# Skip term of a state-space block made on GpSimd and transposed into the sum, one convolution tap on VectorE, new order tables

## The chip, the cores and the metric

The kernel runs on one core of a Trainium2 chip. That core has five engines, each with its own in-order queue: TensorE (PE; its weight loads are listed apart as PEld), VectorE (DVE), ScalarE (ACT), GpSimd (POOL) and SyncE (SP, which only starts transfers here). The engines meet through semaphores: an instruction can wait until a semaphore has reached a count, and adds to one when it is done. The metric is the time of one execution on the device in microseconds (us), lower is better.

## The reference, cut to what matters

The input is four sequences of 2048 rows of 256 numbers. Two blocks follow each other, each with a layer norm ahead of it and one behind it. The first is a state-space block:

```python
xz = einsum('bld,ed->ble', x, in_proj_w);  xr, z = split(xz, 2)      # 512 channels each
xc = silu(conv(xr, conv_w) + conv_b)                                 # causal, 4 taps, each channel alone
dt_in, Bm, Cm = split(einsum('bld,ed->ble', xc, x_proj_w), [16, 32])
dt = softplus(einsum('blr,dr->bld', dt_in, dt_proj_w) + dt_proj_b)
dA  = exp(dt[..., None] * A)                                         # 16 states per channel
dBx = dt[..., None] * Bm[:, :, None, :] * xc[..., None]
h = dA_t * h + dBx_t;   y = einsum('bds,bs->bd', h, C_t)             # over time
y = ys + xc * D                                                      # the skip term
y = y * silu(z);  out = einsum('bld,ed->ble', y, out_proj_w)
```

The second sends each row through one of eight matrices of 256 by 256, chosen by the row's position: `y = x @ W[e].T + b[e]`.

## The kernel before, in words

**Stages.** A prologue loads the weights, sorts the positions by matrix (the routing) and makes chunk 0 ready. Then come 16 chunks of 512 rows (four to a sequence), and at the end 23 tiles of 128 positions by four batches, which do the second block.

**A chunk.** A chunk is 64 units, n = 0 to 63. Unit n is state group g = n // 4 and channel block d = n % 4. For each unit ScalarE makes `dA` (`decay`, four units ahead) and a quarter of the next group's `v` (`scale_u`); TensorE turns `v` by four 128x128 transposes into `bx`, which has two PSUM buffers (`turn_v`); VectorE runs the scan, `hb = dA * hb + bx` (`scan`). After the four scans of a group GpSimd saves the last column (`save`) and multiplies the group by C (`times_c`, one instruction on 128x2048). LAG units behind its own `turn_v`, TensorE adds the group into the four PSUM banks `y`, by transposes that accumulate (`sum_states`, four to a unit). `hb` has room for four groups.

**The skip term.** TensorE makes it by plain float32 products: `skip(c, m)` multiplies `xc` with four diagonal matrices `skip_diag` that hold D, 16 products of 128x128 a chunk; these open the sums in `y`, before the first `sum_states` of the chunk. `skip(c, m)` waits until VectorE has copied bank m of the last chunk out (`out_y`, at the units of `Y_OUT`).

**The convolution.** For each channel block TensorE makes four float32 products of 128x128 by 128x512, one a tap, with diagonal matrices `conv_diag`, in one of the two PSUM banks `turn` (job C, four pieces). ScalarE then makes `xc` and a tanh from the bank (L681, L682), VectorE multiplies them (L1115).

**The order.** Everything else of a chunk is a job with a place written in tables by unit: `PIECES` (TensorE), `DVE_OUT`, `Y_OUT`, `STATS` (VectorE), `ACT_OUT`, `APPLY` (ScalarE), `POOL_AT` (GpSimd, by group). Jobs share the two `turn` banks in the order of `CYCLE`, and a job waits until the one before it in its bank has been read. A job's number of chunks ahead or behind stands beside it: a chunk's units carry the convolution, projections and softplus of the next chunk and the gate and output projection of the last.

**The tiles.** GpSimd copies a tile's row numbers (`set_row`), gathers four tiles ahead, and scatters the four batches of a finished tile. TensorE makes per batch two products with the chosen matrix and one of a single row, `ones_row` with the bias (L1078, L1080), and between batches the transposes of the next tile (L1065). VectorE and ScalarE do the norms.

Of the kernel before, what the change touches and what calls it, by code (L numbers as in the profile page):

```python
# [43 lines left out]
CYCLE = ["C0", "C1", "C2", "C3", "Y0", "Y1", "XP", "Y2", "BT", "D0", "D1", "D2", "D3", "Y3", "O0", "O1", "T0", "T1",  # L44
         "Z0", "Z1", "Z2", "Z3", "X0", "X1", "X2", "U0", "X3", "U1", "U2", "U3"]
# [14 lines left out]
N_PIECES = {"T": 1, "X": 2, "C": 4, "P": 4, "B": 1, "D": 1, "Y": 1, "O": 4, "Z": 2, "U": 1}  # L60
# [13 lines left out]
Y_OUT = {  # L74
    10: (0, 1, 2), 13: (3,)}
ACT_OUT = {
# [12 lines left out]
POOL_AT = {"x1_0": 4, "x1_1": 4, "halo": 3, "log_0": 9, "log_1": 9, "u_0": 9, "u_1": 9, "root": 12, "scale": 13,  # L89
           "weight": 13, "bias": 15}  # L90
AGGR_AT, SP_EXP, SP_LOG = 51, 32, 35
# [5 lines left out]
def bank_of(job):  # L97
    return CYCLE.index(job) % NTURN


def jobs_in_order():

    order = [(f"T{h}", 0) for h in range(NM)] + [(f"X{d}", 0) for d in range(ND)]
    order += [(f"C{d}", 0) for d in range(ND)] + [("XP", 0), ("BT", 0)]
    order += [(f"T{h}", 1) for h in range(NM)] + [(f"X{d}", 1) for d in range(ND)] + [("C0", 1)]
    for c in range(NCH):
        for n in sorted(PIECES):
            order += [(job, c + ahead) for job, i, ahead in PIECES[n] if i == 0 and 0 <= c + ahead < NCH]
    return order


def befores():

    held, found = {}, {}
    for job, k in jobs_in_order():
        found[job, k] = held.get(bank_of(job))
        held[bank_of(job)] = job, k
    return found
# [4 lines left out]
LAST_IN = [[(job, k) for job, k in jobs_in_order() if bank_of(job) == i][-1] for i in range(NTURN)]  # L123
# [10 lines left out]
def sandwich(nc, x, params_in, in_w, xp_w, dt_w, out_w, ln_w, ln_b, code, sigs, route_in, rows_in, norow_in,  # L134
# [9 lines left out]
    with ExitStack() as ctx:  # L144
# [15 lines left out]
        conv_diag = sb("conv_diag", [P, ND, KC, P])  # L160
        skip_diag = sb("skip_diag", [P, ND, P])
# [130 lines left out]
        halo_set = sem("halo_set")  # L292
        sp_exp = sem("sp_exp")
# [8 lines left out]
        hc_done = sem("hc_done")  # L302
        skip_done = sem("skip_done")
# [45 lines left out]
        N_SET = ND * KC + ND + 2  # L349
# [20 lines left out]
        def bank(job, k):  # L370
# [5 lines left out]
            return turn[bank_of(job)]  # L376
# [111 lines left out]
        def _(pool):  # L488
# [64 lines left out]

            def save(c, g):
# [14 lines left out]

# [84 lines left out]
            for k in range(GATHER_AHEAD):  # L654
                set_row(k, 0, k)
# [820 lines left out]
```

## Time and profile before

| what | value |
|---|---|
| median of three runs | 2121.95 us (2117.84 to 2127.59) |
| the profiled execution | 2115.32 us, its span 2113.5 us |
| busy: PE, DVE, ACT, POOL | 94%, 82%, 84%, 79% of the span |
| weight loads (PEld) | 70% |
| chunks | from about 70 to 1872 us, about 113 us each inside |
| tiles | from about 1897 us to the end |

Busy time is the union of an engine's instructions. An instruction on ScalarE or VectorE can overlap the end of the one before it, so its cost in a full queue is the distance from its start to the next start, which is shorter than its duration. A float32 product shows as two rows of TensorE, a transpose as one. Where an engine waited, the row says how long and which instruction released it.

### The profile page before, as it was taken

To read this page: it belongs to the slowest core of one execution; us is meant where nothing else is said; L and a number is where in the kernel's file an instruction comes from. 1 tells how busy PE (TensorE), PEld (TensorE's weight loads), DVE (VectorE), ACT (ScalarE), POOL (GpSimd) and SP (SyncE) were. 2 spreads that over 40 slices of the span, in tenths; PEclk is the share of its full clock that TensorE was granted. 3 is DMA by queue.
4 is the path that set the end of the run, shared out by engine and by line. 5 is a ranking of instruction groups with operands and counts; after the bars stand their busy time and mean duration, and the time that the engine had idled before them with its cause. 6 is when DMAs were issued, how large, how long until landed. Compare 5 with 4: busy or idle time off the path is not lost. (4 is left out here: it accounts for less than half of the span.)

```text
span 2113.5 us, 37780 instructions
## 1 busy us (share of the span) xinstructions
PE 1982.9 (94%) x12100; PEld 1471.7 (70%) x12101; DVE 1730.7 (82%) x2461; ACT 1774.6 (84%) x2880; POOL 1677.4 (79%) x945
## 2 busy tenths in 40 slices
PE   7889999999999999999999999999999997958997
PEld 4567777777777777777777777777777776745654
DVE  5788888888888888888888888988888888865665
ACT  2898889989999998989999989998998888745664
POOL 0498797969798888878897969798888889773766
PEclk9999999999999999999999999999999999988998
DMA  2111111121112121021212111212111021312221
GB/s 86 42 45 46 41 43 46 40 61 46 61 41 66 46 61 43 29 76 36 71 41 68 39 62 42 65 41 66 42 61 38 28 66 36 120 57 67 98 98 47
DMA packets 75871, 116.78 MB, mean 55 GB/s; under 512 B 12901, under 2 KB 38001, under 8 KB 75393
## 3 DMA queue, kind: packets, MB, share of 16 engines
q1 hardware_dynamic: 67442, 97.61, 14.6%
q0 software_dynamic: 8240, 16.81, 2.4%
q8 instruction: 99, 1.62, 0.3%
q14 instruction: 90, 0.74, 0.1%
HBM read 100.72 MB, written 20.99 MB: 58 GB/s over the span
## 5 line engine op out<-in xcount | busy, mean ns | idle before, releaser
L565 POOL TENSOR_TENSOR hb<-hb,cc 128x2048 f32<-128x2048 f32 x255 | 1159.7, 4551 | 88.7 <-DVE hb L1160 55.4
L1160 DVE TENSOR_TENSOR_SCAN hb<-dA,state,bx 128x512 f32<-128x512 f32 x768 | 952.6, 1268 | 157.0 <-PE bx L942 152.5
L723 ACT ACTIVATE dA<-dt,neg_a 128x512 f32<-128x512 f32 x1024 | 733.0, 716 | 75.4 <-DVE hb L1160 67.9
L732 ACT ACTIVATE v<-uT,bT 128x512 f32<-128x512 f32 x1020 | 724.8, 711 | 0.0
L942 PEld LDWEIGHTS bx<-params,v 128*128 128x128 f32 x4096 | 477.5, 142 | 319.8 <-issue 176.3
L942 PE MATMUL bx<-params,v 128*128 128x128 f32 x4096 | 624.6, 277 | 44.5 <-ACT v L732 23.7
L957 PE MATMUL y<-params,hb 128*128 128x128 f32 x4080 | 594.7, 274 | 22.8 <-POOL hb L565 22.8
L957 PEld LDWEIGHTS y<-params,hb 128*128 128x128 f32 x4080 | 476.2, 142 | 27.3 <-POOL hb L565 27.3
L1160 DVE TENSOR_TENSOR_SCAN hb<-dA,bx 128x512 f32<-128x512 f32 x256 | 303.8, 1210 | 67.3 <-PE bx L942 63.2
L893 PE MATMUL turn<-xr,conv_diag 128*128 128x512 f32 x512 | 245.9, 599 | 0.9 <-issue 0.8
L558 POOL COPY state<-hb 128x4 f32<-128x4 f32 x192 | 36.2, 189 | 169.2 <-DVE hb L1160 169.1
L648 POOL DMA_INDIRECT out<-dt,row x92 | 91.6, 996 | 68.9 <-DVE dt L1387 44.4
L888 PE MATMUL turn<-xnT,w_in 128*128 128x512 f32 x256 | 131.8, 615 | 4.1 <-DVE xr L1130 3.2
L893 PEld LDWEIGHTS turn<-xr,conv_diag 128*128 128x128 f32 x512 | 85.8, 191 | 62.7 <-issue 51.8
L911 PE MATMUL turn<-xnT,w_in 128*128 128x512 f32 x256 | 122.2, 600 | 0.0
L923 PE MATMUL turn<-w_out,yg 128*128 128x256 f32 x480 | 118.5, 380 | 0.0
L681 ACT ACTIVATE xc<-turn,cb_half 128x512 f32<-128x512 f32 x64 | 43.4, 678 | 63.1 <-PE turn L893 63.0
L923 PEld LDWEIGHTS turn<-w_out,yg 128*128 128x128 f32 x480 | 84.3, 191 | 7.7
L529 POOL TENSOR_TENSOR spt<-dt,xc 128x512 f32<-128x512 f32 x60 | 74.7, 1275 | 0.0
L523 POOL TENSOR_TENSOR dt<-dt,spt 128x512 f32<-128x512 f32 x60 | 74.6, 1273 | 0.0
L696 ACT ACTIVATE zs<-turn 128x512 f32<-128x512 f32 x64 | 37.6, 592 | 37.5 <-PE turn L911 36.4
L949 PE MATMUL y<-skip_diag,xc 128*128 128x128 f32 x512 | 68.2, 276 | 0.0
(170 smaller groups left out, 2137.5 us busy)
## 6 DMA issues: line engine op xcount, KB each, us to landing
cc<-c_scratch SPq DMA_DIRECT2D x256, 256.0 KB, 3.2
xf<-in_x SPq DMA_DIRECT2D x17, 512.0 KB, 4.0
xb<-in_x SPq DMA_DIRECT2D x15, 512.0 KB, 4.9
x_rows<-ob SPq DMA_DIRECT2D x15, 512.0 KB, 3.2
xc<-in_ffn_w SPq DMA_DIRECT2D x1, 2048.0 KB
out<-dt,row POOLq DMA_INDIRECT x92, 2.4
w_in<-in_in_w SPq DMA_DIRECT2D x1, 1024.0 KB, 7.8
w_out<-in_out_w SPq DMA_DIRECT2D x1, 512.0 KB, 5.4
```

Of the source, the lines that this page charges most:

```text
L529: nc.gpsimd.tensor_tensor(u[:, d, :], dt[k % 2][:, d, :], xc[k % 2][:, d, :], ALU.mult).then_inc(u_done, 1)
L565: nc.gpsimd.tensor_tensor(hb[:, g % HB], hb[:, g % HB], cc[:, j % NCC:j % NCC + 1, :].broadcast_to([P, ND, T]), ALU.mult).then_inc(hc_done, 1)
L648: nc.gpsimd.indirect_dma_start(out=out_rows, out_offset=bass.IndirectOffsetOnAxis(ap=row[i][:], axis=0), in_=go[i % 3][:, DM * b:DM * (b + ...
L723: nc.scalar.activation(dA[:, unit % NDA, :], dt[c % 2][:, d, :], ACT.Exp, scale=neg_a[:, d, g:g + 1]).then_inc(da_done, 1)
L732: nc.scalar.activation(v[j % NV][:, m, :], uT[:, m, :], ACT.Copy, scale=bT[k % 2][:, m, s:s + 1]).then_inc(v_done, 1)
L888: last = nc.tensor.matmul(dst[:], w_in[:, i, P * d:P * (d + 1)], xnT[k % NX][:, i, :], start=(i == 0), stop=end)
L893: last = nc.tensor.matmul(dst[:], conv_diag[:, d, i, :], xr[:, d, i:i + T], start=(i == 0), stop=end)
L911: last = nc.tensor.matmul(dst[:], w_in[:, i, col:col + P], xnT[k % NX][:, i, :], start=(i == 0), stop=end)
L923: nc.tensor.matmul(o, yg[:, b, P * m:P * (m + 1)], w_out[:, b, :], start=(b == 0), stop=False)
L942: last = nc.tensor.transpose(bx[unit % 2][:, P * m:P * (m + 1)], v[j % NV][:, m, P * d:P * (d + 1)], eye[:])
L957: last = nc.tensor.matmul(y[m][:, P * d:P * (d + 1)], hb[:, g % HB, d, P * m:P * (m + 1)], eye[:], start=False, stop=(n == UNITS - 1), is_ ...
L1160: nc.vector.tensor_tensor_scan(hb[:, g % HB, n % ND, :], dA[:, unit % NDA, :], bx[unit % 2][:], state[:, n:n + 1] if c % PER else 0.0, ALU ...
```

## The change

1. **Skip term.** GpSimd makes `xd = xc * D` for each channel block, one instruction on 128x512 (`skip_term`, buffers `xd0` and `xd1`), and TensorE adds it into `y` by 16 transposes a chunk. `skip(c, d)` now goes by channel block, writes all four banks of `y`, and waits for `out_y` of all four.
2. **Convolution.** Tap 0 goes to VectorE (job K): `turn = xr * w0 + turn`, in place in PSUM, between the three products that are left and ScalarE. The halo copy waits for the taps.
3. **Tables.** `CYCLE` and all tables are written anew; LAG is 12 instead of 10.
4. **Waits.** Those that an earlier wait of the same queue covers are left out.
5. **Bias.** In a tile one product of 128x512 per two batches opens their sum, ahead of the matrices.
6. **Row numbers.** `set_row` is written at the end of a tile for the tile after the next gather.

```diff
-        conv_diag = sb("conv_diag", [P, ND, KC, P])
-        skip_diag = sb("skip_diag", [P, ND, P])
+        conv_diag = sb("conv_diag", [P, ND, KC - 1, P])
+        xd = [sb(f"xd{i}", [P, T]) for i in range(2)]
...
+            def skip_term(c, d):
+                pool.wait_ge(xc_done, ND * c + d + 1)
+                wait(pool, skip_done, ND * c + d - 1)
+                nc.gpsimd.tensor_scalar(xd[d % 2][:], xc[c % 2][:, d, :], dsk[:, d:d + 1], 1.0, ALU.mult,
+                                        ALU.mult).then_inc(xd_done, 1)
...
-                    last = nc.tensor.matmul(dst[:], conv_diag[:, d, i, :], xr[:, d, i:i + T], start=(i == 0), stop=end)
+                    last = nc.tensor.matmul(dst[:], conv_diag[:, d, i, :], xr[:, d, i + 1:i + 1 + T], start=(i == 0),
+                                            stop=end)
...
-            def skip(c, m):
-                wait(pe, y_out, NT * (c - 1) + m + 1)
-                for d in range(ND):
-                    last = nc.tensor.matmul(y[m][:, P * d:P * (d + 1)], xc[c % 2][:, d, P * m:P * (m + 1)],
-                                            skip_diag[:, d, :], start=(d == 0), stop=False)
+            def skip(c, d):
+                wait(pe, y_out, NT * c)
+                pe.wait_ge(xd_done, ND * c + d + 1)
+                for m in range(NT):
+                    last = nc.tensor.matmul(y[m][:, P * d:P * (d + 1)], xd[d % 2][:, P * m:P * (m + 1)], eye[:],
+                                            start=(d == 0), stop=False, is_transpose=True)
                 last.then_inc(skip_done, 1)
...
-                act.wait_ge(dt_done, ND * c + d + 1)
+                if g == 0:
+                    act.wait_ge(dt_done, ND * c + d + 1)
...
-                for b in range(BATCH):
-                    o = po[i % 2][b // 2][:, DM * (b % 2):DM * (b % 2 + 1)]
-                    for h in range(NM):
-                        nc.tensor.matmul(o, gT[i % 2][:, h, P * b:P * (b + 1)], w_ffn[:, bass.ds(e, 1), h, :],
-                                         start=(h == 0), stop=False)
-                    last = nc.tensor.matmul(o, ones_row, b_ffn[:, bass.ds(e, 1), :], start=False, stop=True)
...
+                for pair in range(2):
+                    both = po[i % 2][pair][:, :].rearrange("p (b o) -> p b o", b=2)
+                    nc.tensor.matmul(both, ones_row, b_ffn[:, bass.ds(e, 1), :].broadcast_to([1, 2, DM]), start=True,
+                                     stop=False)
+                    for b in (2 * pair, 2 * pair + 1):
+                        for h in range(NM):
+                            last = nc.tensor.matmul(both[:, b % 2, :], gT[i % 2][:, h, P * b:P * (b + 1)],
+                                                    w_ffn[:, bass.ds(e, 1), h, :], start=False,
+                                                    stop=(b % 2 == 1 and h == NM - 1))
...
+                if what == "K":
+                    dve.wait_ge(filled["C"], count(job, k))
+                    nc.vector.scalar_tensor_tensor(src[:], xr[:, d, 0:T], cw[:, d, 0:1], src[:], ALU.mult,
+                                                   ALU.add).then_inc(tapped, 1)
+                    return
```

Of the tables these lines change what stands around the skip term:

```diff
-SKIP = {
-    11: 0, 12: 1, 13: 2, 14: 3}
-SUM_LATE = {
-    15: (0, 1, 2, 3, 4), 17: (5, 6, 7, 8), 20: (9, 10), 21: (11,)}
-LAG = 10
+    12: 0, 13: 1, 14: 2, 15: 3}
+    15: (0, 1), 16: (2, 3, 4), 17: (5,)}
+LAG = 12
-    10: (0, 1, 2), 13: (3,)}
+    11: (0, 1, 2, 3)}
-POOL_AT = {"x1_0": 4, "x1_1": 4, "halo": 3, "log_0": 9, "log_1": 9, "u_0": 9, "u_1": 9, "root": 12, "scale": 13,
-           "weight": 13, "bias": 15}
+POOL_AT = {"x1_0": 1, "x1_1": 3, "halo": 7, "log_0": 9, "log_1": 9, "u_0": 9, "u_1": 9, "root": 12, "scale": 12,
+           "weight": 12, "bias": 13, "xd_0": 1, "xd_1": 2, "xd_2": 2, "xd_3": 2}
```

TensorE around the skip term of a chunk, before (turn is a convolution or other job, bx is `turn_v`, skip_diag the skip term, hb `sum_states`):

```order
L942 MATMUL bx<-params,v 128x128 x8
L949 MATMUL y<-skip_diag,xc 128x128 x4
L893 MATMUL turn<-xr,conv_diag 128x512 x3
L942 MATMUL bx<-params,v 128x128 x4
L949 MATMUL y<-skip_diag,xc 128x128 x4
L942 MATMUL bx<-params,v 128x128 x4
L949 MATMUL y<-skip_diag,xc 128x128 x4
L942 MATMUL bx<-params,v 128x128 x4
L949 MATMUL y<-skip_diag,xc 128x128 x4
L908 MATMUL turn<-params,yg 128x128 x4
L942 MATMUL bx<-params,v 128x128 x4
L957 MATMUL y<-params,hb 128x128 x20
```

TensorE at the same place now:

```order
L987 MATMUL y<-params,hb 128x128 x4
L918 MATMUL turn<-xr,conv_diag 128x512 x2
L969 MATMUL bx<-params,v 128x128 x4
L978 MATMUL y<-params,xd 128x128 x4
L918 MATMUL turn<-xr,conv_diag 128x512
L969 MATMUL bx<-params,v 128x128 x4
L978 MATMUL y<-params,xd 128x128 x4
L969 MATMUL bx<-params,v 128x128 x4
L978 MATMUL y<-params,xd 128x128 x4
L934 MATMUL turn<-params,yg 128x128 x4
L969 MATMUL bx<-params,v 128x128 x4
L978 MATMUL y<-params,xd 128x128 x4
```

The skip term stands one unit later, directly behind the last sums of the old chunk, and each of its steps reads a buffer that GpSimd has made.

GpSimd over the first groups of a chunk, before (hb<-hb,cc is `times_c`, state<-hb is `save`, ob<-ob,xb the residual of an older chunk):

```order
L565 TENSOR_TENSOR hb<-hb,cc 128x2048 x4
L515 COPY xr<-xr 128x4x3
L565 TENSOR_TENSOR hb<-hb,cc 128x2048
L552 TENSOR_TENSOR ob<-ob,xb 128x512 x2
L565 TENSOR_TENSOR hb<-hb,cc 128x2048 x5
```

GpSimd at the first groups of a chunk now:

```order
L574 COPY state<-hb 128x4
L581 TENSOR_TENSOR hb<-hb,cc 128x2048
L567 TENSOR_SCALAR xd<-xc,params 128x512
L561 TENSOR_TENSOR ob<-ob,xb 128x512
L574 COPY state<-hb 128x4
L581 TENSOR_TENSOR hb<-hb,cc 128x2048
L567 TENSOR_SCALAR xd<-xc,params 128x512 x3
L574 COPY state<-hb 128x4
L581 TENSOR_TENSOR hb<-hb,cc 128x2048
L561 TENSOR_TENSOR ob<-ob,xb 128x512
L574 COPY state<-hb 128x4
```

Four skip terms and one half of the residual have moved in ahead of the third `times_c` of the chunk.

## Rows read from the trace of the kernel before

**Rows 1.** The page, busy time and share of the span by engine:

```profile
PE 1982.9 (94%) x12100; PEld 1471.7 (70%) x12101; DVE 1730.7 (82%) x2461; ACT 1774.6 (84%) x2880; POOL 1677.4 (79%) x945
```

**Rows 2.** Windows, two single chunks: length, busy PE, PEld, DVE, ACT, POOL, clock:

```profile
660.01:773.27 113.26, 110.40 (x711) 83.65 (x709) 99.17 (x117) 103.05 (x163) 97.55 (x54) 1.00 0.17 52
...
1000.64:1113.62 112.98, 110.12 (x710) 83.73 (x709) 96.40 (x117) 102.84 (x163) 97.37 (x54) 1.00 0.17 53
```

**Rows 3.** Waits, 660 to 1113 us (four chunks): total us, times, longest:

```profile
DVE hb L1160 <- PE bx L942: 50.7, 63, 3.7
...
POOL state L558 <- DVE hb L1160: 41.4, 19, 4.2
...
ACT dA L723 <- DVE hb L1160: 15.0, 36, 0.9
...
PE y L957 <- POOL hb L565: 4.0, 4, 1.3
...
PE bx L942 <- DVE hb L1160: 2.8, 9, 0.4
...
PE bx L942 <- ACT v L732: 2.3, 9, 0.3
```

**Rows 4.** Timeline, PE around the skip term: start, duration, what, count:

```profile
994.08 1.06 PE L949 MATMUL y<-skip_diag,xc 128*128 128x128 f32 x8
994.97 2.74 PE L893 MATMUL turn<-xr,conv_diag 128*128 128x512 f32 x6
997.55 0.60 PE L942 MATMUL bx<-params,v 128*128 128x128 f32 x4
997.99 1.06 PE L949 MATMUL y<-skip_diag,xc 128*128 128x128 f32 x8
```

**Rows 5.** Timeline, DVE at the same place:

```profile
991.52 0.67 DVE L1115 SCALAR_TENSOR_TENSOR xc<-turn,xc 128x512 f32<-128x512 f32 x1
992.10 1.21 DVE L1160 TENSOR_TENSOR_SCAN hb<-dA,bx 128x512 f32<-128x512 f32 x1
993.23 1.86 DVE L1149 COPY yg<-y 128x512 f32<-128x512 f32 x3
```

**Rows 6.** Timeline, POOL in the second half of a chunk:

```profile
1045.15 4.98 POOL L523 TENSOR_TENSOR dt<-dt,spt 128x512 f32<-128x512 f32 x4
...
1060.03 4.55 POOL L565 TENSOR_TENSOR hb<-hb,cc 128x2048 f32<-128x2048 f32 x1
...
1064.79 4.56 POOL L565 TENSOR_TENSOR hb<-hb,cc 128x2048 f32<-128x2048 f32 x1
...
1069.72 2.28 POOL L506 TENSOR_TENSOR rstd<-var,half_pow 128x12 f32<-128x12 f32 x1
...
1077.34 2.17 POOL L534 TENSOR_SCALAR ob<-ob,rstd,shift 128x256 f32<-128x256 f32 x4
1079.60 2.40 POOL L542 TENSOR_TENSOR ob<-ob,lnw 128x1024 f32<-128x1024 f32 x1
```

**Rows 7.** Timeline, ACT, an instruction without a wait and one with two:

```profile
84.51 0.65 ACT L682 ACTIVATE turn<-turn,cb_half 128x512 f32<-128x512 f32 x1
85.08 0.72 ACT L723 ACTIVATE dA<-dt,neg_a 128x512 f32<-128x512 f32 x1
```

**Rows 8.** Timeline, PE in the tiles; in brackets idle time before and its releaser:

```profile
2010.94 2.07 PE L1078 MATMUL y<-xc,xnT 128*128 x4 [1.93 <-ACT xnT L824]
...
2051.89 1.13 PE L1078 MATMUL y<-xc,xnT 128*128 x4
2052.95 0.69 PE L1080 MATMUL y<-xr,xf 1*128 x2
2053.57 1.13 PE L1078 MATMUL turn<-xc,xnT 128*128 x4
```

**Rows 9.** Timeline, POOL in the tiles, two gathers in a row:

```profile
2044.52 1.06 POOL L639 DMA_INDIRECT hb<-x_rows,row  x1 [0.82 <-POOL row L634]
...
2052.50 1.46 POOL L639 DMA_INDIRECT hb<-x_rows,row  x1 [0.82 <-POOL row L634]
```

More of the change, by code:

```diff
@@ L93 @@
+AGGR_AT, SP_EXP, SP_LOG = 51, 32, 36
 PARAMS = [("eye", P), ("conv_w", ND * KC), ("conv_b", ND), ("dt_b", ND), ("A_log", ND * NS), ("D", ND)]
 ROUTE = [("tri", P), ("prefer", NE), ("reset", PJ * NE), ("steps", NE * PJ), ("tile_no", NTILE * NE)]
-def bank_of(job):
-    return CYCLE.index(job) % NTURN
+OPENING = ([(f"T{h}", 0) for h in range(NM)] + [(f"X{d}", 0) for d in range(ND)] + [(f"C{d}", 0) for d in range(ND)]
+           + [("XP", 0), ("BT", 0)] + [(f"T{h}", 1) for h in range(NM)] + [(f"X{d}", 1) for d in range(ND)]
+           + [("C0", 1)])
@@ L101, in jobs_in_order, with bank_of @@
+def bank_of(job, k):
+    job = job.replace("K", "C")
+    return (OPENING.index((job, k)) if (job, k) in OPENING else CYCLE.index(job)) % NTURN
 def jobs_in_order():
-    order = [(f"T{h}", 0) for h in range(NM)] + [(f"X{d}", 0) for d in range(ND)]
-    order += [(f"C{d}", 0) for d in range(ND)] + [("XP", 0), ("BT", 0)]
-    order += [(f"T{h}", 1) for h in range(NM)] + [(f"X{d}", 1) for d in range(ND)] + [("C0", 1)]
+    order = list(OPENING)
     for c in range(NCH):
@@ L115, in befores @@
     for job, k in jobs_in_order():
-        found[job, k] = held.get(bank_of(job))
-        held[bank_of(job)] = job, k
+        found[job, k] = held.get(bank_of(job, k))
+        held[bank_of(job, k)] = job, k
     return found
 BEFORE = befores()
-LAST_IN = [[(job, k) for job, k in jobs_in_order() if bank_of(job) == i][-1] for i in range(NTURN)]
+LAST_IN = [[(job, k) for job, k in jobs_in_order() if bank_of(job, k) == i][-1] for i in range(NTURN)]
 def parts(tile, names):
@@ L292, in sandwich @@
         halo_set = sem("halo_set")
+        tapped = sem("tapped")
         sp_exp = sem("sp_exp")
@@ L375, in bank @@
                 return y[index(job)]
-            return turn[bank_of(job)]
+            return turn[bank_of(job, k)]
         def saves(c, g):
@@ L568, in beside @@
             def beside(c, g):
+                for d in range(ND):
+                    if g == POOL_AT[f"xd_{d}"]:
+                        skip_term(c, d)
                 for half in range(2):
@@ L653, in _ @@
             pool.wait_ge(table_read, 16)
-            for k in range(GATHER_AHEAD):
+            for k in range(GATHER_AHEAD + 1):
                 set_row(k, 0, k)
@@ L663, in tile @@
                 if after >= GATHER_AHEAD:
-                    set_row(k + GATHER_AHEAD, turn_of + (i + GATHER_AHEAD) // GB, (i + GATHER_AHEAD) % GB)
                     gather(k + GATHER_AHEAD, (i + GATHER_AHEAD) % GB)
                 scatter(k, i)
+                if after > GATHER_AHEAD:
+                    ahead = i + GATHER_AHEAD + 1
+                    set_row(k + GATHER_AHEAD + 1, turn_of + ahead // GB, ahead % GB)
             tiles(pool, tile)
@@ L675, in leave @@
                 src = bank(job, k)
-                act.wait_ge(filled[what], count(job, k))
+                act.wait_ge(tapped if what == "C" else filled[what], count(job, k))
                 if what == "C":
@@ L728, in scale_u @@
                 k, s = j // G, j % G
-                act.wait_ge(u_out, NT * k + m + 1)
-                act.wait_ge(bt_out, k + 1)
-                wait(act, bx_done, ND * (j - NV + 1))
+                if j % G == 0:
+                    act.wait_ge(u_out, NT * k + m + 1)
+                    if m == 0:
+                        act.wait_ge(bt_out, k + 1)
+                if m == 0:
+                    wait(act, bx_done, ND * (j - NV + 1))
                 nc.scalar.activation(v[j % NV][:, m, :], uT[:, m, :], ACT.Copy,
@@ L938, in turn_v @@
                 j = G * c + g
-                pe.wait_ge(v_done, NT * (j + 1))
+                if d == 0:
+                    pe.wait_ge(v_done, NT * (j + 1))
                 wait(pe, scan_done, unit - 1)
@@ L1013, in _ @@
                         sum_states(c, n - LAG)
-                    if c == 0 and n < 2:
-                        piece("C0", 2 + n, 1)
+                    if c == 0 and n == 0:
+                        piece("C0", 2, 1)
                     for job, i, ahead in PIECES.get(n, []):
@@ L1074, in tile @@
                 wait(pe, o_normed, BATCH * (k - 1))
-                for b in range(BATCH):
-                    o = po[i % 2][b // 2][:, DM * (b % 2):DM * (b % 2 + 1)]
-                    for h in range(NM):
-                        nc.tensor.matmul(o, gT[i % 2][:, h, P * b:P * (b + 1)], w_ffn[:, bass.ds(e, 1), h, :],
-                                         start=(h == 0), stop=False)
-                    last = nc.tensor.matmul(o, ones_row, b_ffn[:, bass.ds(e, 1), :], start=False, stop=True)
-                    if b % 2:
-                        last.then_inc(g_mult, 1)
-                    if b == 1 and after > 0:
+                for pair in range(2):
[7 more added lines that the diff above has]
+                                                    stop=(b % 2 == 1 and h == NM - 1))
+                    last.then_inc(g_mult, 1)
+                    if pair == 0 and after > 0:
                         transposes(k + 1, i + 1)
@@ L1157, in scan @@
                         dve.wait_ge(state_saved, saves(c - 1, g))
-                dve.wait_ge(da_done, unit + 1)
                 dve.wait_ge(bx_done, unit + 1)
@@ L1221, in _ @@
             aggregate(1, norms(1))
+            leave("K0", 0)
             leave("C0", 0)
@@ L1242, in _ @@
             for d in range(1, ND):
+                leave(f"K{d}", 0)
                 leave(f"C{d}", 0)
```

26 lines of the change are left out of this document (13 added, 13 removed), and 36 rows, old and new, of tables (ACT_OUT, DVE_OUT, PIECES).

## The prediction

> **What bounds the kernel now.** I read the page first: TensorE is busy for 94% of the span, the others for 79 to 84% [rows 1]. Shares over the whole span mix stages, so next come windows of one chunk each. There TensorE is busy 110.4 of 113.26 us at full clock, ScalarE 103, VectorE 99 (96 where a sequence starts), GpSimd 97.5 [rows 2]. The waits say the same: VectorE waited for `bx` 50.7 us in four chunks, GpSimd for scans 41.4, ScalarE for scans 15.0, while the three releasers that TensorE waited for most come to 4.0, 2.8 and 2.3 [rows 3]. TensorE sets the pace of the chunks. The reader should see how near the others are: take 5% from TensorE and four engines lie within 4 us of each other.
>
> **TensorE, skip term.** Four float32 products of 128x128 take 994.97 - 994.08 = 0.89 us, four transposes of the same size 997.99 - 997.55 = 0.44 us [rows 4]. A chunk has four such groups, so it goes from 3.56 to 1.76 us: 1.8 us less.
>
> **TensorE, tap.** Six convolution rows, three products, fill 997.55 - 994.97 = 2.58 us, 0.86 us a product [rows 4]. Four taps a chunk less: 3.44 us. Together 5.2 us; the load of a chunk falls from 110.4 to 105.2 us.
>
> **VectorE.** The tap has the form of L1115, two tensors of 128x512, one of them in PSUM, which takes 992.10 - 991.52 = 0.58 us in a full queue [rows 5]. Four make 2.3 us: 99.2 + 2.3 = 101.5 us. The tap also lengthens the path from TensorE to `xc` by 0.6 us; the next chunk's convolution has some ten units of slack in the tables, so I count nothing for it. Without that slack it would be four times 0.6.
>
> **GpSimd.** The trace has no `xd`. One bound is the product of two tensors of the same size, 4.98 / 4 = 1.25 us; the other comes from L534, four instructions on half the size that fill 2.26 us, 0.565 each; doubled, 1.13, and less if part of it is fixed [rows 6]. I take 1.1, the nearer operation: 4.4 us a chunk, 97.5 + 4.4 = 101.9 us.
>
> The Trainium skill (GPSIMD Engine Reference, section 4.1 Engine selection) would have elementwise work on VectorE, since GpSimd takes about twice as long for two inputs. Followed here, four more instructions of 0.58 us would put VectorE at 103.8 and leave GpSimd at 97.5; the split as made is the more even one by these rows.
>
> **New wait one: the old sums leave `y` later.** `skip(c, 0)` now needs all four copies. Three copies take 1.86 us, so four, at 0.58 more, about 2.4 [rows 5]. They start after the last sums at unit 11 and after scan 10 (1.21 us [rows 5]). TensorE has, from the end of scan 9: turn, sums (0.44 each), two products (1.72) and the next turn (0.44), 3.0 us, against 1.2 + 2.4 = 3.6. So 0.6 us of waiting, and in units 13 to 15, thin on TensorE, another 0.5 for scans: 1.1 us a chunk. Queued behind it are the next `turn_v`, and so VectorE.
>
> **New wait two: TensorE behind GpSimd.** `times_c` with its `save` comes every 1064.79 - 1060.03 = 4.76 us [rows 6]. Three bursts put GpSimd behind: log and u at group 9 (eight products, 9.9 us); root (2.3 us and three small steps, about 3.0), scale (2.26) and weight (2.4), together 7.6, at 12; bias, a product like weight, 2.4 at 13 [rows 6]. Count from the end of scan 35 with 1.70 us a unit: eight `times_c` and these three bursts end at 58.0, scan 3 of the next chunk at 54.4. Then `times_c` 0, `xd0`, half a residual, `times_c` 1, `xd1`: 58.0 + 4.8 + 1.1 + 1.25 + 4.8 + 1.1 = 71.0. TensorE reaches the second `skip` at about 69. That is 2 us late, of which the thin units hide more than half: 0.7 us a chunk. `xd2` waits for the first `skip`, but GpSimd is later than that anyway.
>
> **LAG 12.** GpSimd gets two more units, 3.4 us, to deliver a group; the longest wait for it was 1.3 us [rows 3]. The 4.0 us in four chunks go: 1.0 us a chunk. GpSimd's queue of a chunk is 16 x 4.76 + 9.9 + 7.6 + 2.4 + 4.4 + 2.5 (residual) = 103 us against 109, so it catches up.
>
> **Waits left out.** An instruction behind two fulfilled waits starts 85.08 - 84.51 = 0.57 us after one of 0.65 us [rows 7]; it starts while that one still ends, so a fulfilled wait costs nothing here. I count zero.
>
> **A chunk.** TensorE's idle time was 113.26 - 110.40 = 2.9 us; less 1.0, plus 1.1 and 0.7 makes 3.7. New length 105.2 + 3.7 = 108.9, 4.4 us less. Fifteen chunks carry the next one's convolution: 66 us. The last one has less on TensorE than on the others; I count nothing.
>
> **Prologue and end.** Taps 1 to 3 of chunk 0 now wait for the routing's small steps on VectorE: +0.4 us. Two more units of sums after the last scan (0.44 each): +0.9 us.
>
> **Tiles.** Between a matrix product and a bias product TensorE loses time: L1078 to L1080 is 1.06 us where four rows of 256 columns, by the 0.43 us of a row of 512 [rows 4], fill 0.86, and the way back 0.62 instead of 0.43, 0.2 us at each change [rows 8]. Eight changes a tile become four: 0.8 us less, 23 tiles, at most 19 us. But GpSimd needs nearly as long: its gathers are 7.98 us apart [rows 9], against 4 x 1.68 and eight transposes of 0.11, 7.6 us, on TensorE, and four scatters, a gather and a row copy do not change; the new place of `set_row` gives the same sequence in the queue. I take 0.25 us a tile, 6 us, with bounds 0 and 19. A TensorE that waits in every tile may also fall to the lower clock: after a wait of 1.93 us four rows took 2.07 us instead of 1.13 [rows 8].
>
> **Sum.** 2115.3 - 66 + 0.4 + 0.9 - 6 = 2044.6 us on the scale of the profiled execution. The median of the runs lies 6.6 us above that execution, so 2051 us.
>
> **The rivals.**
> *All of the relief arrives.* The tables fit and neither new wait is seen: idle time 2.9 - 1.0 = 1.9, chunk 107.1, 6.2 x 15 = 93, tiles 10 us: 2115 - 102 + 7 = 2020 us. For it: TensorE ran at 97% before, with tables made for that mix. Against it: three engines with 7 to 16 us of slack keep only 4 to 5.
> *Four even engines.* Each burst on one stalls the rest; the idle time grows to 6.3, chunk 111.5, 1.75 x 15 = 26: 2115 - 26 - 6 + 8 = 2091 us. For it: ScalarE's table loads, VectorE's groups of jobs and GpSimd's bursts lie in different units.
> *TensorE is not the bound.* Its busy rows may hide room, and the round of all engines sets 113 us: 2117 us, only the tiles' gain. Against it the starts in [rows 4], which leave no gap between groups, and the waits for `bx`. The Trainium skill (Perfetto Trace Analysis, Identifying the Most-Contended Engine) speaks for this rival: matmul busy time is no good measure, weight loads are better, and those stand at 70% [rows 1].
> *GpSimd becomes the bound, slower.* GpSimd's 15.7 us of idle time a chunk may be no slack: if it stays as long behind in its full groups and waits as long for scans in the empty ones, its 4.4 us are simply added, TensorE waits for them at `skip`, and a chunk takes 117.6 us: 16 x 4.4 = 70, 2115 + 70 - 6 + 8 = 2187 us. It decides once GpSimd comes to `xd1` more than 6 us after TensorE wants it, the 4.4 us gained and what the thin units hide; I estimate 2.
>
> **How the numbers follow.** Forecast (2030 to 2075) 0.57, all of the relief 0.17, four even engines 0.14, TensorE not the bound 0.06, GpSimd the bound 0.06. What can be told from no change is about 0.5%, 11 us. Faster gets 0.57 + 0.17 + 0.13 = 0.87, same 0.07, slower 0.06. The range runs from 2015, the first rival with a little of the tiles' bound, to 2100, the even engines; outside are the last two rivals and a rest of the others, about 0.17.
>
> **What would show it.** Right: chunks of 108 to 110 us with TensorE at 105 and 100% clock; the transposes of `xd` four in 0.44 us; the tap at 0.67 us; `xd` at 1.0 to 1.25 us; waits of TensorE for `out_y` and `xd` of 1 to 2 us a chunk; the wait for `times_c` gone; GpSimd as the engine that the tiles wait for. Wrong: `xd` rows far above 1.25 us, scans longer beside them, TensorE idle over 6 us a chunk, or half clock through the tiles.

## The result, and the profile after

The changed kernel takes 2091.06 us in the median of four runs (2087.2 to 2094.46), the kernel before 2124.26 in the same comparison (2117.84 to 2127.59). The ratio is 0.985, with a 95% interval of 0.981 to 0.988: 33 us faster, where 71 were forecast. The direction and the range (2015 to 2100) hold; the size is under half. The profiled execution of after took 2093.48 us. That of before, 2115.32 us, was a quick one (eleven more of its runs, beside the first experiments, took 2116.6 us at a mean granted clock of 0.980 to 2136.3 at 0.969), so the two profiles differ by 22 us only.

Where these 22 us lie, by the first row of the skip term in each chunk: 15 chunk lengths give 21.9 us (66 were forecast), the stretch behind the last of these rows 2.5, and the prologue takes back 2.6. The twelve chunks inside, the third length to the fourteenth, went from 113.26 to 112.27 us in the mean, where 108.9 was forecast.

The page, busy time by engine, against [rows 1]:

```profile
PE 1923.1 (92%) x11624; PEld 1427.4 (68%) x11625; DVE 1763.3 (84%) x2517; ACT 1773.2 (85%) x2880; POOL 1718.6 (82%) x1009
```

TensorE is busy 60 us less, GpSimd 41 and VectorE 33 more. Windows of single chunks, with the columns of [rows 2]:

```profile
761.63:874.42 112.79, 107.86 (x684) 81.17 (x685) 100.93 (x121) 102.86 (x163) 100.33 (x56) 0.98 0.17 53
...
986.86:1097.02 110.16, 105.96 (x686) 80.04 (x685) 97.74 (x121) 102.80 (x163) 98.95 (x58) 1.00 0.17 54
```

VectorE at 100.93 and GpSimd at 100.33 are near the forecast 101.5 and 101.9, and ScalarE is where it was. TensorE is idle for 4.9 us in the first chunk, not 3.7, and its mean clock is 0.98. The second chunk ran at full clock and is 2.6 us shorter. It begins a sequence; the one four chunks earlier, which does too, took 111.83 us.

The waits over four chunks (648.84 to 1097.02 us), with the columns of [rows 3]:

```profile
DVE hb L1197 <- PE bx L969: 26.1, 36, 2.4
POOL state L574 <- DVE hb L1197: 22.3, 14, 3.1
ACT dA L745 <- DVE hb L1197: 21.3, 41, 1.6
DVE xnT L1164 <- PE turn L909: 14.0, 4, 3.5
...
PE bx L969 <- ACT v L757: 9.8, 9, 2.1
...
PE bx L969 <- DVE hb L1197: 7.1, 15, 0.9
ACT ob L713 <- PE turn L952: 6.7, 4, 1.7
...
PEld y L978 <- DVE yg L1186: 1.3, 4, 0.3
...
PE y L978 <- POOL xd L567: 0.3, 1, 0.3
```

VectorE waits for TensorE half as long as before (26.1 against 50.7), and the wait for `times_c` (4.0) is gone. The two waits that the prediction looked for, for the old sums and for `xd`, come to 0.3 and 0.1 us a chunk. Another one is large: TensorE waits 2.5 us a chunk for `v`, where it was 0.6, once 2.1 us at a stretch. The timeline of TensorE and ScalarE around that wait (start, duration, engine, line, what; in brackets idle time before and its releaser):

```profile
804.32 0.38 PE L952 MATMUL turn<-params,xnT 128*128 128x128 f32 x2
...
804.53 0.60 PE L909 MATMUL turn<-params,xf 128*128 128x128 f32 x4
804.74 0.59 ACT L713 COPY ob<-turn 128x512 f32<-128x512 f32 x1 [1.66 <-PE turn L952]
...
805.34 1.28 ACT L736 ACT_TABLE_LOAD   x1
...
806.63 1.91 ACT L736 ACTIVATE spt<-spt 128x2048 f32<-128x2048 f32 x1
...
808.56 1.28 ACT L745 ACT_TABLE_LOAD   x1
...
810.62 1.02 PE L937 MATMUL turn<-xnT,w_in 128*128 128x512 f32 x2
...
813.70 0.66 PE L969 MATMUL bx<-params,v 128*128 128x128 f32 x4 [2.05 <-ACT v L757]
...
816.04 1.91 PE L937 MATMUL turn<-xnT,w_in 128*128 128x512 f32 x2
```

This is the **log gap**. The new tables put all four pieces of output projection O1, and the transposes T0 of the next rows, into unit 35. ScalarE waits 1.66 us for the last piece of O1, copies O1, and only then makes softplus's log between two table loads. From 805.34 to 809.86 it is busy with these and makes no `v`; with the wait and the copies ahead, no `v` starts for 8.6 us, where it was 7.0 before. TensorE has little left in units 36 to 39 and runs dry at unit 40. Before, the log stood at unit 35, ahead of the copy of O1 (now at 36, behind it), part of O1 lay in units 36 and 37, under the log, and the wait for `v` was 0.3 us at most [rows 3]. After the wait a float32 product that took 1.02 us takes 1.91: TensorE's lower clock. Windows of 10 us, same columns, before the wait and around it:

```profile
800.00:810.00 10.00, 10.00 (x67) 8.44 (x66) 6.11 (x8) 8.28 (x11) 6.69 (x5) 1.00 0.30 97
810.00:820.00 10.00, 7.95 (x39) 5.46 (x38) 6.84 (x9) 8.60 (x15) 9.92 (x9) 0.83 0.02 9
```

The wait of 2.05 us is in each of the thirteen chunks from the second to the fourteenth. In eight of them the clock falls behind it. In three it falls at another place, some 25 us behind the first row of the skip term, where TensorE had no idle time at all:

```profile
895.00:905.00 10.00, 10.00 (x52) 7.25 (x50) 7.94 (x11) 8.31 (x14) 6.61 (x2) 0.83 0.12 29
```

In two, the one that begins at 986.86 among them, it does not fall. The kernel before has three such falls, near the second place. One fall costs 1.7 us wherever it lies: 111.83 and 110.16 us are chunks at the same place of a sequence, with one and with none.

The skip term itself, against [rows 4 to 6], from the timeline of all engines:

```profile
764.19 0.69 POOL L567 TENSOR_SCALAR xd<-xc,params 128x512 f32<-128x512 f32 x1 [0.42 <-PE y L978]
...
765.08 0.60 PE L978 MATMUL y<-params,xd 128*128 128x128 f32 x4
...
765.52 0.60 PE L934 MATMUL turn<-params,yg 128*128 128x128 f32 x4
765.62 0.73 DVE L1147 SCALAR_TENSOR_TENSOR turn<-xr,params,turn 128x512 f32<-128x512 f32 x1
```

Four transposes of `xd` take 0.44 us from start to start, as forecast; the tap 0.73 (0.67 was named); `xd` 0.69, below the 1.0 to 1.25 that were named.

The tiles, against [rows 8, 9], TensorE and a gather:

```profile
1994.79 1.12 PE L1107 MATMUL y<-xr,xf 1*128 x2 [2.26 <-ACT xnT L849]
1995.84 3.68 PE L1111 MATMUL y<-xc,xnT 128*128 x8
...
2039.15 1.04 PE L1095 MATMUL y<-params,hb 128*128 128x128 f32 x8
...
2041.41 1.07 POOL L658 DMA_INDIRECT hb<-x_rows,row  x1 [0.82 <-POOL row L653]
...
2045.97 1.04 PE L1095 MATMUL y<-params,hb 128*128 128x128 f32 x8
```

At full clock a tile takes TensorE 2045.97 - 2039.15 = 6.82 us, 0.75 less than the same distance before. Gathers lie 7.94 us apart in the mean of 17 (8.20 before); so TensorE waits, once 2.26 us, and eight products behind that take 3.68 us, not 1.99. From the first gather to the end it is 206.2 us, where it was 215.7.

### The profile page after: what moved, and what is told of

It reads as the page before. It is cut to its first block and busy times, and to the rows that moved or that the text cites. A ratio compares the mean times of both kernels' runs of the same rounds, so it can differ in the third digit from the quotient of the medians.

```text
span 2091.7 us, 33392 instructions
## 1 busy us (share of the span) xinstructions
PE 1923.1 (92%) x11624; PEld 1427.4 (68%) x11625; DVE 1763.3 (84%) x2517; ACT 1773.2 (85%) x2880; POOL 1718.6 (82%) x1009
## 5 line engine op out<-in xcount | busy, mean ns | idle before, releaser
L969 PE MATMUL bx<-params,v 128*128 128x128 f32 x4096 | 643.8, 280 | 91.2 <-ACT v L757 54.0
L987 PE MATMUL y<-params,hb 128*128 128x128 f32 x4080 | 614.2, 276 | 2.9 <-POOL hb L581 2.8
L987 PEld LDWEIGHTS y<-params,hb 128*128 128x128 f32 x4080 | 485.4, 143 | 4.2 <-POOL hb L581 4.2
L918 PE MATMUL turn<-xr,conv_diag 128*128 128x512 f32 x384 | 187.3, 599 | 3.7 <-DVE xc L1152 3.7
L937 PE MATMUL turn<-xnT,w_in 128*128 128x512 f32 x256 | 134.9, 610 | 1.3 <-DVE zs L1158 1.3
L913 PE MATMUL turn<-xnT,w_in 128*128 128x512 f32 x256 | 130.1, 619 | 0.9 <-DVE xnT L1164 0.9
L918 PEld LDWEIGHTS turn<-xr,conv_diag 128*128 128x128 f32 x384 | 63.7, 192 | 39.0 <-issue 33.8
L930 PE MATMUL turn<-dbl,w_dt 16*128 16x512 f32 x120 | 67.2, 639 | 0.1
L922 PE MATMUL turn<-xc,w_xp 128*48 128x512 f32 x128 | 61.4, 602 | 0.1
```

The lines of the kernel that those rows point to most:

```text
L913: last = nc.tensor.matmul(dst[:], w_in[:, i, P * d:P * (d + 1)], xnT[k % NX][:, i, :], start=(i == 0), stop=end)
L918: last = nc.tensor.matmul(dst[:], conv_diag[:, d, i, :], xr[:, d, i + 1:i + 1 + T], start=(i == 0), stop=end)
L937: last = nc.tensor.matmul(dst[:], w_in[:, i, col:col + P], xnT[k % NX][:, i, :], start=(i == 0), stop=end)
L969: last = nc.tensor.transpose(bx[unit % 2][:, P * m:P * (m + 1)], v[j % NV][:, m, P * d:P * (d + 1)], eye[:])
L987: last = nc.tensor.matmul(y[m][:, P * d:P * (d + 1)], hb[:, g % HB, d, P * m:P * (m + 1)], eye[:], start=False, stop=(n == UNITS - 1), is_ ...
```

## The experiments

**The log gap, taken away.** In the first, softplus's log becomes another exponential, so that ScalarE loads no tables around it.

```diff
-                nc.scalar.activation(spt[:], spt[:], ACT.Ln, bias=1.0).then_inc(sp_log, 1)
+                nc.scalar.activation(spt[:], spt[:], ACT.Exp, scale=-1.0).then_inc(sp_log, 1)
```

> The changed kernel with the softplus logarithm of the chunks replaced by a second exponential, so ScalarE loads no function tables there (the values are not the reference's). Theory, log gap: two table loads and the log keep ScalarE from making v, TensorE runs out at unit 40, waits 2.05 us and then runs some 3.4 us at half clock. Then 2.6 us less on ScalarE removes most of the wait and the clock stays full: chunks of 112.8 us become 109 to 110, the whole 35 to 55 us shorter than the changed kernel, 2036 to 2056 us. Rival, four even engines: stalls come everywhere in turn, ScalarE is at 103 of 112.8 us and not the bound; the chunk falls by at most 0.7 us, the whole by under 12 us, about 2080.

Measured: 2050.51 us (2046.41 to 2052.97), ratio 0.963 [0.959, 0.967], 41 us less than the changed kernel. Chunks take mostly 108.5 to 109.1 us. The table loads, 2.6 us of ScalarE's stretch without `v`, are on the path.

**Useless work for TensorE in the gap.** Two products of 128x512 whose result is overwritten, in unit 39.

```diff
+                    if n == 39:
+                        free("Z1", c)
+                        for again in range(2):
+                            nc.tensor.matmul(bank("Z1", c)[:], w_in[:, 0, DI + P:DI + 2 * P], xnT[c % NX][:, 0, :],
+                                             start=True, stop=True)
```

> The changed kernel with useless work added on TensorE: at unit 39 of every chunk two products of 128x512 (1.72 us) are made into the bank that the next job overwrites. Theory, log gap with the clock as a part: the added work fills most of the 2.05 us wait at unit 40, so the clock stays at its full level through the units behind it (10 us windows there show 1.00 instead of 0.83) and the chunk gets shorter by 1 to 1.7 us in spite of the work: 15 to 27 us less than the changed kernel. Rival, the wait alone costs, not the clock: no change (the work is hidden in the wait) within 5 us. Rival, four even engines with TensorE as the tightest: up to 1.7 us a chunk longer, 20 to 27 us more.

Measured: 2078.9 us (2068.6 to 2084.51), ratio 0.977 [0.973, 0.981]: 12 us faster than without the useless work, a little less than was expected. Chunks of 112.77 us became 111.1. The wait at unit 40, in TensorE's timeline:

```profile
1470.60 0.66 PE L969 MATMUL bx<-params,v 128*128 128x128 f32 x4 [0.33 <-ACT v L757]
```

Two chunks still took 112.77. In those two the clock fell at the other place, with TensorE busy throughout:

```profile
660.00:670.00 10.00, 10.00 (x53) 7.38 (x51) 7.94 (x11) 8.44 (x14) 6.79 (x3) 0.83 0.19 54
```

Behind the gap it fell in none. The added work fills the wait and frees no time of its own, so the gain is the clock's: 112.77 - 111.1 = 1.7 us a chunk.

**Units 35 to 45 in another order, first try.** O1 is spread over 35 to 38, T1 goes to 40, the gate products Z to 39 and 42 to 45, X0 to 43; the copies and statistics move with them (not shown).

```diff
-    35: [("O1", 0, -1), ("O1", 1, -1), ("O1", 2, -1), ("O1", 3, -1), ("T0", 0, 2)], 36: [("T1", 0, 2)],
+    35: [("O1", 0, -1)], 36: [("O1", 1, -1), ("T0", 0, 2)], 37: [("O1", 2, -1)], 38: [("O1", 3, -1)],
+    39: [("Z0", 0, 0), ("Z0", 1, 0)], 40: [("T1", 0, 2)], 42: [("Z1", 0, 0), ("Z1", 1, 0)],
```

> The changed kernel with the second half of the output projection (job O1) no longer all at unit 35 but at units 35 to 38, both pieces of Z0 at 39, T1 at 40, Z1 at 42, X0 at 43 and Z2 at 44 and 45, and their copies moved with them, so that TensorE has work that needs no v while ScalarE is at the log, as it had before. Same work. Theory, log gap: wait and half clock at unit 40 go, 2 to 3 us a chunk, 30 to 45 us less than the changed kernel, 2046 to 2061 us. Rival, four even engines: the stall moves elsewhere, within 8 us of the changed kernel.

Measured: 2171.1 us (2168.71 to 2176.26), ratio 1.021 [1.018, 1.024]: slower than both. The waits over four chunks (640 to 1100 us) name a new one:

```profile
DVE stats L1133 <- DMA xf<-in_x: 31.6, 4, 8.8
```

The load of the next rows may start only when T1 has read the last ones. With T1 four units later, VectorE stands 7.9 us a chunk before the statistics of rows that have not landed. The wait for `v` at unit 40 is gone in the thirteen chunks, so the gap's place was right; the repair hit another dependence.

**The same, second try.** O1 in 35, 36 and 37, T1 in 39, both Z1 in 41, the copies for O1 later and the statistics that need the load in units 46 and 47.

```diff
-    35: [("O1", 0, -1), ("O1", 1, -1), ("O1", 2, -1), ("O1", 3, -1), ("T0", 0, 2)], 36: [("T1", 0, 2)],
-    37: [("Z0", 0, 0)], 38: [("Z0", 1, 0)], 39: [("Z1", 0, 0)], 41: [("Z1", 1, 0)], 42: [("X0", 0, 2), ("X0", 1, 2)],
+    35: [("O1", 0, -1)], 36: [("O1", 1, -1), ("T0", 0, 2)], 37: [("O1", 2, -1), ("O1", 3, -1)],
+    38: [("Z0", 0, 0), ("Z0", 1, 0)], 39: [("T1", 0, 2)], 41: [("Z1", 0, 0), ("Z1", 1, 0)], 42: [("X0", 0, 2), ("X0", 1, 2)],
...
-    31: [("D3", 1)], 36: [("O0", -1), ("O1", -1)], 40: [("Z0", 0)], 41: [("Z1", 0)], 47: [("Z2", 0)], 53: [("Z3", 0)],
+    31: [("D3", 1)], 36: [("O0", -1)], 38: [("O1", -1)], 40: [("Z0", 0)], 42: [("Z1", 0)], 47: [("Z2", 0)], 53: [("Z3", 0)],
...
-    4: [(2, 2)], 19: [(2, 3)], 32: [(2, 0)], 37: [(1, 2)], 38: [(1, 3)], 39: [(0, 2)], 41: [(2, 1)], 43: [(1, 1)],
-    44: [(0, 1)], 45: [(0, 3), (0, 0)], 47: [(1, 0)]}
+    4: [(2, 2)], 19: [(2, 3)], 32: [(2, 0)], 39: [(2, 1)], 41: [(1, 2)], 42: [(1, 3)], 43: [(1, 1)],
+    46: [(0, 1), (0, 2)], 47: [(0, 3), (0, 0)], 48: [(1, 0)]}
```

> The changed kernel with the job O1 at units 35 to 37 (its copy behind the log), Z0 at 38, T1 at 39, Z1 at 41, and the layer norm sums that read the next x at 46 and 47, so that they do not wait for its transfer (in the first reordering they waited 7.9 us a chunk for it). Same work. Theory, log gap: TensorE has work without v during the log, wait and half clock at unit 40 go: chunks of 112.8 become 110 to 111, the whole 25 to 45 us shorter than the changed kernel, 2046 to 2066 us. Rival, four even engines: the stall moves to the copies of O1 or T1, within 8 us of the changed kernel or slower.

Measured: 2059.02 us (2057.88 to 2061.16), ratio 0.968 [0.964, 0.972]. It beats both kernels, the changed one by 32 us. A chunk's window, and the waits over four chunks (640 to 1090 us):

```profile
752.38:862.95 110.57, 106.79 (x687) 80.27 (x687) 101.04 (x121) 103.02 (x163) 100.15 (x56) 1.00 0.17 54
```

```profile
PE bx L969 <- DVE hb L1197: 10.2, 22, 0.8
...
DVE xnT L1164 <- PE turn L952: 4.7, 4, 1.2
PE bx L969 <- ACT v L757: 2.9, 5, 0.6
```

The wait for `v` is back at 0.7 us a chunk, the clock at 1.00 (one chunk of the thirteen has a fall, at the other place), and TensorE's idle time is 3.8 us, where 3.7 was forecast for the changed kernel. The edit moves TensorE's pieces and also puts ScalarE's copy of O1 behind the log; which of the two shortens the wait was not separated.

**The bias alone.** The kernel before, with part 5 of the change and nothing else.

```diff
-                    last = nc.tensor.matmul(o, ones_row, b_ffn[:, bass.ds(e, 1), :], start=False, stop=True)
...
+                for pair in range(2):
+                    both = po[i % 2][pair][:, :].rearrange("p (b o) -> p b o", b=2)
+                    nc.tensor.matmul(both, ones_row, b_ffn[:, bass.ds(e, 1), :].broadcast_to([1, 2, DM]), start=True,
+                                     stop=False)
```

> The kernel before with only the bias product of the tiles made for two batches at once. Theory: GpSimd's scatters bound the tiles; the gathers come 7.95 instead of 8.2 us apart, 4 to 6 us less in all. Rival, TensorE bounds the tiles: 0.8 us a tile, 15 to 19 us less. Rival, the clock falls in the tiles: 0 or some us more.

Measured: 2109.88 us (2106.15 to 2113.91), ratio 0.992 [0.988, 0.995], 16 us less than before with an interval of 11 to 25. By its profile it is less: 209.1 us from the first gather to the end, 6.6 below before, with gathers 8.02 us apart. The prologue alone differs by 4.4 us between these two profiles, though nothing in it was changed. Only the tiles were edited, and there the profiles show about 7 us; why the medians differ by more stays open.

**GpSimd's product left out.** TensorE transposes `xc` itself; GpSimd's instruction and the wait for it are gone too.

```diff
-                    last = nc.tensor.matmul(y[m][:, P * d:P * (d + 1)], xd[d % 2][:, P * m:P * (m + 1)], eye[:],
+                    last = nc.tensor.matmul(y[m][:, P * d:P * (d + 1)], xc[c % 2][:, d, P * m:P * (m + 1)], eye[:],
```

> The changed kernel without GpSimd's product with D: TensorE transposes xc itself, so the skip term lacks D and GpSimd has 4.4 us a chunk less; nobody waits for xd. Theory, log gap: GpSimd has slack and TensorE waited 0.3 us in four chunks for xd, so within 6 us of the changed kernel. Rival, GpSimd's added work took the gain: 2 to 4 us a chunk, 30 to 65 us less.

Measured: 2080.03 us (2075.22 to 2087.26), 11 us less than the changed kernel, where at most 6 were expected. Chunks inside, however, are the same (112.78, 112.45, 111.83 us; two that kept their clock took 111.1): the product is hidden there. Its cost shows in the last chunk, 4.7 us less from the first row of the skip term to the last scan. Another 7.0 us of the two profiles' difference lie between the last scan and the first gather and are not the product's (see the end, below).

**VectorE's tap left out.**

```diff
-                    dve.wait_ge(filled["C"], count(job, k))
-                    nc.vector.scalar_tensor_tensor(src[:], xr[:, d, 0:T], cw[:, d, 0:1], src[:], ALU.mult,
-                                                   ALU.add).then_inc(tapped, 1)
```

> The changed kernel without the tap on VectorE, so the convolution has three taps: VectorE has 2.3 us a chunk less and ScalarE gets the bank earlier. Theory, log gap: the gap stands, VectorE is not the bound there; 0 to 10 us less than the changed kernel. Rival, VectorE's added work took the gain: 1.5 to 2.3 us a chunk, 25 to 37 us less.

Measured: 2079.28 us (2075.31 to 2081.32), 12 us less than the changed kernel, where at most 10 were expected. Chunks inside are 0.9 us shorter in the mean for 2.3 us of work taken away. Part of that is the clock, which fell in eight chunks instead of eleven; at the same place and the same clock they are 0.2 to 0.6 us shorter. Most of the tap is hidden.

**The waits put back**, all that part 4 leaves out (two of the places).

```diff
-                if g == 0:
-                    act.wait_ge(dt_done, ND * c + d + 1)
+                act.wait_ge(dt_done, ND * c + d + 1)
...
-                if d == 0:
-                    pe.wait_ge(hc_done, G * c + g + 1)
+                pe.wait_ge(hc_done, G * c + g + 1)
```

> The changed kernel with all the waits that it left out put back. Theory (the prediction's): a fulfilled wait costs nothing, within 5 us of the changed kernel, 2086 to 2096 us. Rival: each of some 190 waits a chunk costs its queue a few hundredths of a us; 2 to 4 us a chunk on ScalarE, 30 to 60 us more.

Measured: 2092.97 us (2091.57 to 2099.48), ratio 0.984 [0.980, 0.989], 2 us from the changed kernel, as expected. The medians show no cost, but the chunks do. This window is to be held against 761.63:874.42 of the changed kernel; both have one fall of the clock, behind the gap:

```profile
760.52:873.83 113.31, 107.61 (x686) 81.78 (x685) 101.11 (x121) 102.80 (x163) 100.31 (x56) 0.98 0.17 52
```

It is 0.52 us longer, with TensorE idle for 5.7 us instead of 4.9. In nine pairs of chunks at the same place and with the same clock the difference is 0.3 to 0.7 us, always the same way: some 8 us in all. The two profiles are level because here the clock fell in nine chunks instead of eleven, and because the way from the last scan to the first gather happened to be 7 us shorter.

**The tap back on TensorE**, once in the changed kernel, once in the second order: four products a block and no work on VectorE.

```diff
-                    last = nc.tensor.matmul(dst[:], conv_diag[:, d, i, :], xr[:, d, i + 1:i + 1 + T], start=(i == 0),
+                        nc.tensor.matmul(dst[:], conv_diag[:, d, i, :], xr[:, d, 0:T], start=True, stop=False)
+                    last = nc.tensor.matmul(dst[:], conv_diag[:, d, i, :], xr[:, d, i + 1:i + 1 + T], start=False,
                                             stop=end)
```

> The changed kernel with four products a channel block on TensorE again and no tap on VectorE (for want of room the fourth uses the weights of tap 1, so xc is not the reference's): 3.44 us a chunk more on TensorE, 2.3 less on VectorE, order as in the changed kernel. Theory, log gap: TensorE is not the bound over the whole chunk, but it is outside of the gap, where these products lie; 1.5 to 3 us a chunk more, 25 to 45 us above the changed kernel, 2115 to 2135. Rival, TensorE is not the bound at all now: under 10 us more.

> The reordered kernel (O1 spread over the log) with four products a channel block on TensorE again and no tap on VectorE (the fourth uses the weights of tap 1, so xc is not the reference's). Theory: without the gap TensorE is the bound nearly everywhere; 2.7 to 3.4 us a chunk more, 43 to 55 us above the reordered kernel, 2102 to 2114. Rival, four even engines: VectorE's 2.3 us less pays for half of it, 15 to 25 us more, 2074 to 2084.

Measured: 2097.26 us (2092.04 to 2099.88), ratio 0.988 [0.983, 0.992], in the changed kernel: 3.44 us more on TensorE in each of 16 chunks add 6 us in all, where 25 to 45 were expected. In the second order 2087.02 us (2081.3 to 2090.4), ratio 0.984 [0.980, 0.988]: 28 us more, between the two ranges that were named, and chunks of 112.53 for 110.57, so 1.96 us of 3.44. The first result has its reason in two rows of TensorE's timeline and a window of 10 us around them:

```profile
704.01 0.66 PE L969 MATMUL bx<-params,v 128*128 128x128 f32 x4 [2.05 <-ACT v L756]
704.50 0.60 PE L987 MATMUL y<-params,hb 128*128 128x128 f32 x4
```

```profile
700.00:710.00 10.00, 7.95 (x48) 5.53 (x47) 7.66 (x10) 9.99 (x18) 9.92 (x10) 1.00 0.06 22
```

The wait for `v` is the same 2.05 us, but here the clock stays at 1.00, as it does behind the wait in all but two of the thirteen chunks. Where both kernels keep the clock, the chunk at the same place takes 112.32 us here and 110.16 in the changed kernel: 2.2 us of 3.44, near the 1.96 of the second order. So the changed kernel loses in most chunks 1.7 us to the clock that this one keeps, and what it gains by less work is all but used up.

## Why the prediction was right or wrong

**The chunk is the step that failed**: "TensorE's idle time was 113.26 - 110.40 = 2.9 us; less 1.0, plus 1.1 and 0.7 makes 3.7. New length 105.2 + 3.7 = 108.9". Most chunks take about 112.8 (112.27 in the mean of the twelve). The 3.9 us between come in three pieces:

- *The clock behind the log gap, 1.7 us* (112.77 to 111.1 with the filler). Of the thirteen chunks eleven lost their clock, eight of them behind the gap; two did with the filler and one in the second order, none behind it. Before, three did. The step took from the tables only what they did to `SKIP`, `out_y` and LAG. It did not ask what the new order takes away from under ScalarE's log, a stretch of 4.5 us without `v` that stands in the trace of before too; the table loads are named only in a rival.
- *The rest of the gap, 0.5 us* (111.1 with the filler to 110.57 in the second order).
- *TensorE's load, 1.7 us.* The terms themselves were right: over 16 chunks the convolution's rows fell by 245.9 - 187.3 = 58.6 us (3.7 a chunk, 3.44 forecast) and the skip term's by 68.2 - 40.1 = 28.1 (1.8, as forecast). But the rows of `turn_v` and `sum_states`, the same number of instructions, rose from 1219.3 to 1242.8 us between before and the second order, 1.5 a chunk. Four transposes show as 0.60 us and follow each other every 0.44 [rows 4]; where nothing follows at once, the other 0.16 counts as busy. So the load falls by 3.6 us, not 5.2, and the 1.5 us are idle time that wears the mark of busy time. That reading is argued from the rows; the tap put back into the second order agrees, as 3.44 us more raise a chunk's busy time by 2.5 (106.83 to 109.33). That such relief arrives in part only is shown by the same run: chunks are longer by 1.96 us of 3.44.

The second order mends the first two: its 15 chunk lengths are 48.6 us shorter than those of before, where 21.9 came and 66 were forecast. The 17 us that are still missing are left to the third piece.

**The two new waits** were over-priced at first sight: 0.6 us for the sums is 0.3, 0.7 for `xd` is 0.1. But waits for scans, put at 0.5, rose from 2.8 to 7.1 us in four chunks, by 1.1. In all at most 1.5 where 1.8 stood; the mechanism was right, its split was not. Only in the last chunk, where no next convolution covers them, are they longer: 1.40 us for the sums and 1.94 for `xd`.

**GpSimd's `xd`** takes 0.69 us, not 1.1. Both bounds came from unlike rows, a product of two tensors and four short instructions with two operands a row. The Trainium skill (GPSIMD Engine Reference, section 4.1 Engine selection), whose rule of about twice VectorE's time for two inputs the prediction weighed, says in the same row that one-input work runs at roughly line rate there. The trace agrees: 0.69 us for one tensor, 1.25 for two, and 0.73 for the tap on VectorE. The error cost nothing, as the work is hidden.

**LAG 12** did what was forecast: TensorE waits for `times_c` in one row of 0.2 us, not 4.0. **Waits left out** were counted as nothing from one pair of rows on ScalarE [rows 7]; put back, they cost 0.3 to 0.7 us a chunk. Which queue pays was not found. **VectorE's and GpSimd's added work** is mostly hidden inside, as the sum assumed; at the same clock the tap still costs a chunk 0.2 to 0.6 us, and the product shows only in the last chunk, where the sum had zero.

**The tiles** came to 206.2 us from the first gather, 9.5 less, where 6 were forecast. The nine other profiles with the same tiles give 205.9 to 209.5, the bias alone 209.1, so the bias explains the gain as far as these can tell. Gathers 0.26 us closer are the 0.25 a tile of the prediction, and GpSimd's pace is the bound it named. The fall of the clock behind a wait, named there as a possibility, is in several tiles; [rows 8] had the pattern.

**The end** was put at +0.9 us. From the last scan to the first gather it is 34.7 us after, 27.7 before. VectorE makes the last four products with C there, while GpSimd is at the layer norm of an older chunk. In the changed kernel, and below with the waits put back:

```profile
1850.74 7.92 DVE L1205 TENSOR_TENSOR hb<-hb,cc 128x512 f32<-128x512 f32 x4
1851.01 2.68 POOL L551 TENSOR_TENSOR ob<-ob,lnw 128x1024 f32<-128x1024 f32 x1
1858.71 3.68 PE L1075 MATMUL y<-params,hb 128*128 128x128 f32 x16 [5.28 <-DVE hb L1205]
```

```profile
1854.28 3.64 POOL L543 TENSOR_SCALAR ob<-ob,rstd,shift 128x256 f32<-128x256 f32 x4
1855.65 2.80 DVE L1199 TENSOR_TENSOR hb<-hb,cc 128x512 f32<-128x512 f32 x4
1858.51 1.97 PE L1069 MATMUL y<-params,hb 128*128 128x128 f32 x16 [0.41 <-DVE hb L1199]
```

Where GpSimd's product of 128x1024 begins first, VectorE's second and third product take 2.85 and 2.82 us instead of 0.68, about as long as GpSimd's beside them, and TensorE behind them sums in 3.68 us instead of 1.97. Where VectorE comes first, GpSimd's fourth small step takes 2.03 us instead of 0.55, and VectorE's products go on at 0.68. Seven of the twelve profiles have the second case (27.6 to 27.7 us), four the first (34.0 to 34.7), and the second order lies between (29.9). About half a microsecond decides which comes first, so these 7 us look like chance and not like the change's doing; that was not tried. A difference of two profiles can hold them.

**The rivals.** "Four even engines" named 2091 us, which is what came, by a mechanism that holds for half of it. It saw stalls spread over four engines and has the third piece on its side. Over half lies at one spot, and moving seven of TensorE's pieces there, with the copies and statistics that belong to them, removes it. That its number came is luck. "TensorE is not the bound" would read the 6 us for the tap put back as its proof; the Trainium skill's page behind it (Perfetto Trace Analysis, Identifying the Most-Contended Engine) doubts matmul busy time as a measure, and so far the runs agree, since 3.44 us of it were worth 2.2 in one order and 1.96 in the other, at the same clock. That they were worth so much says that TensorE is the bound in part; the 6 us are what the clock leaves of it.

## What to carry to other kernels

When a hand-written order is made anew, look for each long stretch in which a producer is deaf (here 4.5 us of log and table loads) and count what its consumer has to do meanwhile, before and after; the instruction counts of the change do not tell it. Price a relief on a queue that waits often by less than its busy time: in a gap, the tail of a row counts as busy. And where a consumer runs dry, moving work into the gap comes first, with an eye on who waits for the piece that moves: here the same idea cost 80 us with T1 a unit later still and the statistics of the new rows left where they were.

## What the runs showed of the hardware that was not expected

- Work that nobody needs made the kernel 12 us faster, because TensorE kept its clock: 112.77 to 111.1 us a chunk.
- The same wait of 2.05 us was followed by a window at 0.83 in eight chunks of the changed kernel and at 1.00 in five, and it stayed at 1.00 in most chunks of a kernel that does 3.44 us more of work a chunk. Other falls came with TensorE busy for 10.00 of 10 us. What decides it stays open.
- Products of two tensors on VectorE took 2.8 us instead of 0.68 while GpSimd made one of 2.67 us, and the other way round a step of GpSimd took 2.03 instead of 0.55. VectorE's scans (1.28 us at most) show nothing of this beside `times_c`.
- Waits that were already fulfilled cost 0.3 to 0.7 us a chunk, which the medians (2092.97 and 2091.06 us) do not show.
